# Two-layer transformer on eight cores: expert slabs gathered in two parts, with five changes of order and buffering beside it

## What was changed

Five changes of order and buffering: in attention B the projections alternate between two PSUM buffers and the turn of a unit follows one unit later in the prologue; the cosine and sine tables are fetched in the join before; the weights of attention A's q and k are fetched after those of v have landed, k first; in a join ScalarE evacuates turned tiles and values at the start of its iteration; the feed-forward's first matrix is fetched in the third join, once that join's own weights are there. Beside them, a slab is gathered in two parts, from two tables of weights and with a semaphore each.

```diff
 # attention B
-            cosf, sinf = [K.sb(es, f"{tag}_{n}", [128, T], BF16) for n in ("cos", "sin")]
+            cosf, sinf, tab_ld = swap
...
-                        if rope and u > 0:
-                            t.wait_ge(*qk_out(u))
-                        if not rope and u > 1:
-                            t.wait_ge(*qk_out(u - 1))
-                    mm = t.matmul(pj[0 if rope else u % 2][:], w[...
+                        if u > 1:
+                            t.wait_ge(*(t2_done if rope else qk_out)(u - 1))
+                    mm = t.matmul(pj[u % 2][:], w[...
...
                 def turn(u):
                     t.wait_ge(*qk_out(u + 1))
-                    if u > 0:
-                        t.wait_ge(*t2_done(u))
-                    t.matmul(pj[1][:], K.swapb[:], raw[u % 2][:], start=True, stop=True).then_inc(sw_done.h, 1)
+                    t.matmul(pj[u % 2][:], K.swapb[:], raw[u % 2][:], start=True, stop=True).then_inc(sw_done.h, 1)
...
                 for u in range(unit_end[0]):
                     for dt in range(NDT):
                         project(u * NDT + dt)
-                    if rope:
-                        turn(u)
+                    if rope and u > 0:
+                        turn(u - 1)
+                if rope:
+                    turn(unit_end[0] - 1)
...
-                if rope:
-                    g.dma_start(out=cosf[:], in_=swap[0]).then_inc(tab_ld.h, 16)
-                    g.dma_start(out=sinf[:], in_=swap[1]).then_inc(tab_ld.h, 16)
 # head of attention A
                 g.dma_start(out=values[0][:], in_=values[1]).then_inc(wv_ld.h, 16)
+                V.ones(g)
+                g.wait_ge(*wv_ld(1))
                 for tile, source, sig in fetch:
                     g.dma_start(out=tile[:], in_=source).then_inc(sig.h, 16)
-                V.ones(g)
 # joins
+                    if late:
+                        g.wait_ge(*w_ld(1))
+                    for tile, source, sig in late:
+                        g.dma_start(out=tile, in_=source).then_inc(sig.h, 16)
...
             def _(s):
                 for k in range(NTT + (5 if values is None else 8)):
+                    i = k - 5
+                    if 0 <= i < NTT:
+                        s.wait_ge(*tr_done(i + 1))
+                        s.activation(out=feature_cols(dst, i), in_=as_blocks(ptr[i % 2]),
+                                     func=AF.Identity).then_inc(out_done.h, 1)
+                    i = k - 8
+                    if i >= 0 and values is not None:
+                        s.wait_ge(*V.mm(i + 1))
+                        out, pv = V.place(i)
+                        s.activation(out=out, in_=pv, func=AF.Identity).then_inc(V.out.h, 1)
                     i = k - 1
...
-                    i = k - 5
...
 # experts
                         if n >= NS:
+                            g.wait_ge(*g3_mm(2 * (n - NS) + 2))
+                        else:
+                            g.wait_ge(*w_ld[s](1))
+                        g.indirect_dma_start(out=wsl[s][:, 0:8192], out_offset=None, in_=w13,
+                                             in_offset=bass.IndirectOffsetOnAxis(ap=w_idx[:, n:n + 1], axis=0),
+                                             bounds_check=rows, oob_is_err=False).then_inc(w_ld[s].h, 16)
+                        if n >= NS:
                             g.wait_ge(*sl_done(n - NS + 1))
                         else:
-                            g.wait_ge(*w_ld[s](1))
-                        g.indirect_dma_start(out=wsl[s][:], out_offset=None, in_=w123,
+                            g.wait_ge(*w2_ld[s](1))
+                        g.indirect_dma_start(out=wsl[s][:, 8192:SLABW], out_offset=None, in_=w2,
                                              in_offset=bass.IndirectOffsetOnAxis(ap=w_idx[:, n:n + 1], axis=0),
-                                             bounds_check=rows, oob_is_err=False).then_inc(w_ld[s].h, 16)
+                                             bounds_check=rows, oob_is_err=False).then_inc(w2_ld[s].h, 16)
...
             def down(t, n):
                 j, s = n // NS, n % NS
+                t.wait_ge(*w2_ld[s](j + 2))
                 t.wait_ge(*g_done(2 * n + 2))
 # feed-forward
-                for f in range(4):
-                    g.dma_start(out=wi[:, f * 8192:(f + 1) * 8192], in_=W["wiT"][:, f * 8192:(f + 1) * 8192]
-                                ).then_inc(wi_ld[f].h, 16)
```

More of the change, by code:

```diff
@@ L235, in stage_attention @@
         pj = [K.ps(es, f"{tag}_pj{i}", [128, CH]) for i in range(2)]
-        tab_ld, wo_ld = K.gsig("tab_ld"), wo[2]
+        wo_ld = wo[2]
         pj_done, qk_out, sw_done, t2_done, t1_done = [
@@ L260, in project @@
                     if dt == 0:
-                        if rope and u > 0:
-                            t.wait_ge(*qk_out(u))
-                        if not rope and u > 1:
-                            t.wait_ge(*qk_out(u - 1))
-                    mm = t.matmul(pj[0 if rope else u % 2][:], w[:, dt * width + o * 128:dt * width + (o + 1) * 128],
+                        if u > 1:
+                            t.wait_ge(*(t2_done if rope else qk_out)(u - 1))
+                    mm = t.matmul(pj[u % 2][:], w[:, dt * width + o * 128:dt * width + (o + 1) * 128],
                                   U[:, dt * T + c * CH:dt * T + (c + 1) * CH], start=(dt == 0), stop=(dt == NDT - 1))
@@ L336, in bring @@
                             v.wait_ge(*t1_done(u - 1))
-                        v.tensor_copy(out=raw[u % 2][:], in_=pj[0][:]).then_inc(qk_out.h, 1)
+                        v.tensor_copy(out=raw[u % 2][:], in_=pj[u % 2][:]).then_inc(qk_out.h, 1)
                     else:
@@ L342, in sine @@
                     c = units[u][2]
+                    if u == 0:
+                        v.wait_ge(*tab_ld(2))
                     v.wait_ge(*sw_done(u + 1))
@@ L345, in sine @@
                         v.wait_ge(*turned(u - 1))
-                    v.tensor_tensor(out=t2[u % 2][:], in0=pj[1][:], in1=sinf[:, c * CH:(c + 1) * CH],
+                    v.tensor_tensor(out=t2[u % 2][:], in0=pj[u % 2][:], in1=sinf[:, c * CH:(c + 1) * CH],
                                     op=ALU.mult).then_inc(t2_done.h, 1)
@@ L360, in _ @@
                 ends = [s for s in range(NSTEP) if last_of_chunk(s)]
-                if rope:
-                    v.wait_ge(*tab_ld(2))
                 for u in range(unit_end[0]):
                     bring(u)
-                    if rope:
-                        sine(u)
+                    if rope and u > 0:
+                        sine(u - 1)
+                if rope:
+                    sine(unit_end[0] - 1)
                 for s in range(NSTEP):
@@ L420, in _ @@
                 normalise(PAIRS * NCH - 1)
-        K.end(tab_ld, 2 if rope else 0)
+        if rope:
+            K.end(tab_ld, 2)
         for q, n in ((pj_done, NU), (qk_out, NU), (sw_done, NU * rope), (t2_done, NU * rope), (t1_done, NU * rope),
@@ L604, in stage_join @@
 def stage_join(K, tag, xin, xnew, dst, src=None, weight=None, base=None, moe=None, u_rows=None, rms_w=None, values=None,
-               fetch=()):
+               fetch=(), late=()):
     nc = K.nc
@@ L1177, in stage_route, with stage_moe @@
             K.end(q, n)
-def stage_moe(K, hrow, w123, wsl, w_ld, w_idx, x_idx, ys):
+def stage_moe(K, hrow, w13, w2, wsl, w_ld, w2_ld, w_idx, x_idx, ys):
     nc = K.nc
@@ L1340, in stage_moe @@
             K.end(w_ld[s], NB + 1)
+            K.end(w2_ld[s], NB + 1)
         for i in range(NX):
@@ L1423, in stage_router, with stage_ffn @@
             K.end(q, n)
-def stage_ffn(K, U, xam, W, xin, xout):
+def stage_ffn(K, U, xam, W, wi, wi_ld, xin, xout):
     nc = K.nc
@@ L1431, in stage_ffn @@
     with contextlib.ExitStack() as es:
-        wi = K.sb(es, "D_wi", [128, NF * 1024], BF16)
         wo = K.sb(es, "D_wo", [128, NF * 1024], BF16)
@@ L1441, in stage_ffn @@
         P = Pipe(K, es, "DO")
-        wi_ld = [K.gsig(f"wi_ld{i}") for i in range(4)]
         wo_ld, bt_ld, bias_ld = K.gsig("wo_ld"), K.gsig("bt_ld"), K.sig("bias_ld", 16)
@@ L1816, in build_fused_program @@
                         "ln1": [128, D], "ln2": [128, D], "cosF": [128, T], "sinF": [128, T],
-                        "w123": [NEXP * NS * 128, SLABW]})
+                        "w13": [NEXP * NS * 128, 8192], "w2": [NEXP * NS * 128, 4096]})
     WC = weights("c_", {"wkT": sq, "wvT": sq, "wrT": sq, "woT": sq, "vecs_pp": [128, 5 * NDT]})
@@ L1838, in build_fused_program @@
             wv = K.sb(es_t, "A_wv", [128, NDT * D], BF16)
-            stage_ln_head(K, "A1", xin, U, (wv, WA["wvT"], vp), ((wq, WA["wqT"], wq_ld), (wk, WA["wkT"], wk_ld)))
+            stage_ln_head(K, "A1", xin, U, (wv, WA["wvT"], vp), ((wk, WA["wkT"], wk_ld), (wq, WA["wqT"], wq_ld)))
         stage_attention(K, "A", U, wq, wk, vp, attn_o, (wq_ld, wk_ld), (wo, WA["woT"], wo_ld))
@@ L1846, in build_fused_program @@
```

(28 more changed lines are left out.)

## The computation

```python
x = x + _layernorm(_L0_attn_ref(_layernorm(x), q_heads, k_heads, v_heads, output_proj))   # 16 heads, causal
x = x + _layernorm(_L0_ffn_ref(_layernorm(x), ln1_w, ln2_w, wqkv, wo, gate_w, w13, w2))
x = x + _layernorm(_L1_attn_ref(_layernorm(x), ...))      # W_k, W_v, W_r, the WKV scan, W_o
x = x + _layernorm(_L1_ffn_ref(_layernorm(x), ...))       # relu(x wi + lora of the top-1 expert) wo

def _L0_ffn_ref(x, ...):                 # grouped attention with rope, then 8 experts, top 2
    h = _rmsnorm(x, ln1_w)
    ...                                  # q, k turned by cos and sin, 4 key heads for 16 heads
    x = x + jnp.einsum('bso,ho->bsh', attn, wo)
    h = _rmsnorm(x, ln2_w).reshape(-1, HID)
    topw, topi = jax.lax.top_k(rprobs, TOPK)
    ...
    for e in range(E):
        w1, w3 = w13[e, :FFN], w13[e, FFN:]
        g = jax.nn.silu(h @ w1.T) * (h @ w3.T)
        out = out + jnp.einsum('tf,hf->th', g, w2[e]) * wfull[:, e:e + 1]
    return x + out.reshape(B, S, HID)
```

## Where the time went without the edit

| what | value |
|---|---|
| median of 3 runs | 3836.05 us |
| profiled execution, time / span of its slowest core (4) | 3828.28 / 3826.7 us |
| spans of the eight cores | 3766.7 to 3826.7 us |
| TensorE matmul, busy | 2797.3 us (73%) |
| VectorE, ScalarE, GpSimd, busy | 1411.1, 1288.3, 688.8 us |
| expert stage, 1427 to 2622 us of the span | TensorE 1032 busy of 1195 us, granted clock 0.93 |
| attention A, 200 to 665 us | TensorE 360 busy of 465 us, clock 0.91 |
| attention B, 850 to 1300 us | TensorE 328 busy of 450 us, clock 0.83 |
| feed-forward, 3330 to 3826 us | TensorE 473 busy of 496 us, clock 0.98 |

### One profiled run, no edit

How to read it: one execution, slowest core, us unless ns; L and a number is a source line. 1 busy time by engine, 2 the same in 40 slices (tenths; PEclk the granted TensorE clock), 3 DMA queues, 4 the chain that set the end, 5 groups by cost and what they waited for, 6 DMA issues and landing times. The chain is left out here.

```text
span 3826.7 us, 46168 instructions; the slowest of 8 cores (3766.7 to 3826.7 us)
## 1 busy us (share of the span) xinstructions
PE 2797.3 (73%) x16114; PEld 1473.0 (38%) x16360; DVE 1411.1 (37%) x1695; ACT 1288.3 (34%) x1722; POOL 688.8 (18%) x679
## 2 busy tenths in 40 slices
PE   4999965477777729788877888994126735589998
PEld 2333322222222327566655665773012312233343
DVE  3465654345455431111111111114878866010111
ACT  3467743355456311011100111112564535212221
POOL 1133320144343011011100101111115530000000
PEclk9999987788888869989988998997558869799999
DMA  6100034400000671886397548105701123640011
GB/s 156 23 1 1 1 88 144 105 1 1 1 1 1 202 176 33 150 151 127 79 169 137 105 94 159 41 28 187 275 17 18 24 58 143 121 110 23 34 45 39
DMA packets 69566, 312.38 MB, mean 82 GB/s; under 512 B 16608, under 2 KB 17504, under 8 KB 63328
## 3 DMA queue, kind: packets, MB, share of 16 engines
q0 software_dynamic: 28736, 169.75, 24.3%
q1 hardware_dynamic: 40608, 139.66, 10.4%
HBM read 774.23 MB, written 78.64 MB: 223 GB/s over the span
## 5 line engine op out<-in xcount | busy, mean ns | idle before, releaser
L1265 PE MATMUL M_pg<-M_xT,M_w 128*128 128x256 bf16 x2944 | 391.6, 292 | 159.4 <-DMA M_w<-b_w,B_widx 159.4
L1293 ACT ACTIVATE M_gs<-M_pg 128x512 f32<-128x512 f32 x184 | 109.8, 597 | 949.0 <-PE M_pg L1265 949.0
L1321 DVE TENSOR_TENSOR M_g<-M_gs,M_pg 128x512 bf16<-128x512 f32 x184 | 126.5, 688 | 804.2 <-PE M_pg L1275 804.2
L1265 PEld LDWEIGHTS M_pg<-M_xT,M_w 128*128 128x128 bf16 x2944 | 301.9, 104 | 225.7 <-issue 168.1
L1275 PE MATMUL M_pg<-M_xT,M_w 128*128 128x256 bf16 x2944 | 364.5, 279 | 0.0
L327 ACT ACTIVATE B_E<-B_pss 128x1024 bf16<-128x1024 f32 (+1 forms) x320 | 276.6, 896 | 194.2 <-PE B_pss L307 192.5
L1244 PE MATMUL M_py<-M_w,M_g 128*128 128x512 bf16 x1381 | 312.9, 379 | 4.8
L327 ACT ACTIVATE A_E<-A_pss 128x1024 bf16<-128x1024 f32 (+1 forms) x320 | 274.1, 899 | 112.3 <-PE A_pss L307 111.0
L1275 PEld LDWEIGHTS M_pg<-M_xT,M_w 128*128 128x128 bf16 x2944 | 295.4, 100 | 42.5
L1226 POOL DMA_INDIRECT M_w<-b_w,B_widx x92 | 91.5, 995 | 1020.4 <-PE M_py L1244 996.9
L1481 PE MATMUL D_psi<-D_U,D_wi 128*128 128x512 bf16 x1000 | 242.0, 382 | 24.3 <-DMA D_wi<-d_wiT 22.9
(11 more groups left out here) (280 smaller groups left out, 3932.6 us busy)
## 6 DMA issues: line engine op xcount, KB each, us to landing
xm<-J_x SPq DMA_DIRECT2D x48, 512.0 KB, 3.0
ys<-M_yo SPq DMA_DIRECT2D x46, 512.0 KB, 3.7
J_x<-xm SPq DMA_DIRECT2D x32, 512.0 KB, 5.0
M_w<-b_w POOLq DMA_DIRECT2D x4, 3072.0 KB, 33.3
A_x<-xin SPq DMA_DIRECT2D x16, 512.0 KB, 4.9
J_x<-xin SPq DMA_DIRECT2D x16, 512.0 KB, 6.3
res<-J_u SPq DMA_DIRECT2D x16, 512.0 KB, 5.0
B_r<-res SPq DMA_DIRECT2D x16, 512.0 KB, 6.2
```

Of the source, the lines that this page charges most:

```text
L1265: mm = t.matmul(pg[2 * m % 3][:, f * BT:(f + 1) * BT], wsl[s][:, dt * 512 + (2 * fp + f) * 128:dt * 512 + (2 * fp + f + 1) * 128], xT[j % ...
L1293: s.activation(out=gs[m % 2][:], in_=pg[2 * m % 3][:], func=AF.Silu).then_inc(sil_done.h, 1)
L1321: v.tensor_tensor(out=gb[n % 2][:, (m % 2) * 512:(m % 2 + 1) * 512], in0=gs[m % 2][:], in1=pg[(2 * m + 1) % 3][:], op=ALU.mult).then_inc(g ...
```

## Expected

TensorE was taken to carry the kernel, its matmuls 2797 of 3827 us. Its waits were priced one by one: 120, 50, 45, 15, 35 and 10 sum to 275, of which 265 were taken, giving 3572 us, range 3510 to 3650.

## Measured

The edit saved 4.3% of the run time.

The changed kernel takes 3672.59 us (median of 10 runs) against 3835.3 us (10 runs of the kernel before beside it): a ratio of 0.9574, 95% interval 0.9552 to 0.9597, so 163 us less where 264 us were forecast. The profiled execution took 3655.56 us with a span of 3653.8 us on its slowest core, core 4 again.

A forecast was written before the change was run, and what follows sets the result against it.

The forecast's parts named there:

- The expert stage: 120 us forecast: Expert stage: some 105 us from shorter waits for slabs of weights, some 15 us from the clock after fewer waits.
- The forecast of 105 us: Expert stage, TensorE's waits for slabs: about 17 of 23 us saved at each of seven changes of expert.
- a start of w1 and w3 one slab (11 us) earlier: Expert stage: gathering w1 and w3 as soon as their products end starts the queue about 11 us earlier.
- a third of 20 us for a w2 part that nobody waits for: Expert stage: w2 of the last slab, a third of 20 us, need not have landed when its first products start.
- the 15 us forecast: Expert stage: fewer waits slow fewer first matmuls (3.18 or 3.52 us, about 1.9 at full clock), some 15 us back.
- The feed-forward: 35 us forecast: Feed-forward: weights arrive during the third join, 22.9 us; with a shorter second-matrix wait and warmer start, 35 in all.
- its rival for a slower kernel: Split gathers slow the queue, 168 us more; early weights crowd the third join by 60; kernel near 3900 us; slower: 0.02.
- The first join: 50 us forecast: First join: about ten tiles wait 7.8 us each for values, third join's 2.7; ScalarE's new order lifts that, 50 us.
- Attention B: 60 us forecast with the tables: Rotary attention: 45 us from the second buffer and a better clock, and 15 from tables fetched early.
- 15 were booked for it: Rotary attention: cosine and sine tables fetched early, 15 us.
- booked at 45 us: Rotary attention: waits of 58.7 us for VectorE's copy go with the second buffer; with a better clock, 45 us.
- The rest, head and tails of the joins: 10 us forecast: The head and the tails of the joins: 10 us less.

## Review

### Why the prediction was wrong in size

The forecast was 264 us less; measured were 163 us less, 172.9 in the two traces of the slowest core. The expert stage, the first join, attention B and the feed-forward all gained, and by the waits that were named; the sum failed in the size of four of its five terms.

**The main cause of what was measured.** The largest part of the 172.9 us is the slabs gathered in two parts: w1 and w3 are asked for earlier, and their products no longer wait until w2 of the same slab has landed too. The expert stage gave 76.5 us, attention B 58.9, the first join 32.8 and the feed-forward's early weights about 10 (26.5 less in router and feed-forward, 16.6 more in the third join). The first is shown by its undoing: with whole slabs, and everything else changed, the stage was back at 1193.9 us (1194.7 before, 1118.2 after; as a mean over eight cores 1158.4, 1154.9 and 1091.8).

**The expert stage: 120 us forecast, 76.5 had.** The queue does limit a change of expert, as the prediction had it: the slabs that TensorE waits for start 15 to 22 us apart before and after, where it needs 11. The forecast of 105 us rested on a start of w1 and w3 one slab (11 us) earlier, and on a third of 20 us for a w2 part that nobody waits for. The step that failed is the start. GpSimd issues its gathers in the order of the program, and the gather of w1 and w3 of slab n stands behind the w2 gather of slab n-1, which waits for the last product of another slab, and, at the first slab of a block, behind two gathers of token rows. At one change it left 27.5 us ahead of its first product where it left 21.0 us ahead before; an 11 us earlier start would be 32. With w1 and w3 held back to the old start, the waits for slabs were 100.8 us as a mean over the eight cores, with the early start 82.3, with whole slabs 131.8: so the late w2 part brought 31 us and the early start 18.5 (15 us on the six cores that are steadiest), where about 40 and 65 were forecast (6.7 and 11 of 17.7 us per change, scaled to the 105; seven times 17 would even be 119). The other test is the order itself: with the gather of w1 and w3 put one place ahead of the w2 gather, and the token rows behind, it left 34.7 us ahead, the waits fell to 49.4 us on core 4, 110 less than before and near the 105 forecast (as a mean over the eight cores from 128.9 to 41.4, 87.5 less), and the kernel came to 0.940 of the time before, not 0.957. The Trainium skill says in "DMA: Bandwidth & Descriptors", Anatomy of one DMA, that "any semaphore wait happens on the issuing sequencer before dispatch"; the trace agrees: a gather whose buffer was free left only after another gather's wait. Put ahead of it, it left 3.5 us before that gather (1407.13 and 1410.58 us), and the two gathers of token rows, 2.5 us of issue, made up most of the rest of the 7.2 us between 27.5 and 34.7; that split is read from the two timelines, no run moved one without the other. A smaller error: changes were counted as seven equal ones, but two of them follow each other without a pause in one burst, and its waits fell only from 47.8 to 40.0 us (31.4 in the kernel with the new order of issue, where one wait or none is left at each of the others). The clock gave more than the 15 us forecast: the same matmuls of the stage took 24 us less (1069.0 against 1044.7 us in the groups of lines), at a granted clock of 0.96 instead of 0.93.

**The feed-forward: 35 us forecast, 10 had.** The wait for the first matrix (22.9 us) and the one for the second (11.3) went as forecast, but 8.5 us of waiting for D_bt, a load that is still made at the start of the feed-forward, came up behind them: router and feed-forward gave 26.5 us. What was left out of the sum is the price in the third join. One load of x there took 22.7 us to land (median 3.8 us), ScalarE waited 12.67 us for it, and TensorE 14.4. These are the load and ScalarE's wait in the changed kernel, the first line a summary of one line of SyncE's issues:

```profile
DMA to landing us min/median/max: 3.6/3.8/22.7
```

```profile
3031.48 1.15 ACT L787 ACTIVATE J_x<-J_x,J3p_nb 128x1024 f32<-128x1024 f32 x1 [12.67 <-DMA J_x<-xm]
```

In the first 57 us of that join the DMA engines were 0.98 busy, 0.30 with the fetch put back into the feed-forward. There the join took 128.9 us instead of 143.0, no load of x in its loop took more than 6.2 us to land, and TensorE's longest wait for VectorE was 3.4 us; router and feed-forward took 27.8 us more. Over the eight cores the early fetch nets 7.5 us. The prediction had named this crowding, at 60 us, only in its rival for a slower kernel; it was there at 16.6 us, and it belonged in the sum. The Trainium skill, "DMA: Bandwidth & Descriptors", Issuing engines are not separate DMA queues, says that copies started by different engines run on the same 16 DMA engines and interleave; the 22.7 us of a load on SyncE's queue beside GpSimd's fetch agree with it.

**The first join: 50 us forecast, 32.8 had.** The cause was right: with ScalarE's old order alone put back, the wait for values was 66.8 us again and the join about 200 us long (199.0 us, 159.8 with the new order, same core). The term was the wait of a tile for its values (7.8 us) above the third join's 2.7, for ten tiles. The trace of before has eight tiles with that wait (7.8 to 8.1 us), which would make 41. And when that wait fell from 66.8 to 8.2 us, the wait of the output projection for VectorE rose in this join from 26.8 to 50.6 us: 0.2 us or nothing in the tiles whose values waited before, 3.2 to 3.4 us in nearly every tile after. The clock has a part too. TensorE is idle over a third of the time, and in most tiles its 16 matmuls take 5.1 to 5.3 us, in some 3.6. Two neighbouring tiles (window, length, busy us of the engines, granted clock, DMA share, GB/s):

```profile
608.35:616.50 8.15, 4.93 (x35) 2.72 (x33) 5.78 (x12) 4.28 (x10) 0.00 (x0) 1.00 0.42 123
616.50:626.34 9.84, 6.41 (x34) 3.16 (x33) 5.79 (x12) 5.41 (x11) 0.00 (x0) 0.83 0.69 217
```

The same loop takes 8.15 us at a granted clock of 1.00 and 9.84 at 0.83. That leaves 1.4 us to the 6.8 of the third join, which has no values and fewer VectorE operations; which of these holds them was not tried.

**Attention B: 60 us forecast with the tables, 58.9 had.** The waits of projections and turns for VectorE fell from 76.1 to 33.6 us, a wait of 9.6 us among them that ended when VectorE had the tables (15 were booked for it). The granted clock of the stage rose from 0.83 to 0.88, and the same matmuls took 18.5 us less:

```profile
739.00:1263.00 524.00, 381.02 (x1608) 121.03 (x1640) 250.36 (x240) 277.91 (x321) 219.73 (x243) 0.83 0.04 7
```

```profile
708.00:1173.00 465.00, 362.56 (x1608) 117.67 (x1638) 249.92 (x240) 277.55 (x321) 218.54 (x241) 0.88 0.03 5
```

So waits and clock, booked at 45 us, gave about 51 (33 and 18.5), and the tables 9.6 instead of 15: that the sum of 60 came out so near is in part luck. The waits for the copy went, as forecast, but 12.9 us more of waiting before turns and 12.9 for another VectorE operation came up in their place. No run changed this part alone; that the buffers and the tables did it is read from the two traces.

**The rest, head and tails of the joins: 10 us forecast, none had.** Head and attention A took 1.6 us more on the slowest core (1.8 less as a mean of eight); the second join gave 2.6, and the wait for the third join's weights rose from 48.8 to 55.1 us.

### What to carry to other kernels

A gather can start only when every wait ahead of it in its engine's program has passed: to price an earlier start, read the issuing engine's timeline, list what stands ahead of the instruction, and put the gather with the earliest condition first. A prefetch moved into a stage that lives from its own loads is to be priced there too, with both signs in the sum. And where one wait in a loop over three engines is taken away, ask which wait holds the loop next, and at what clock, before the whole of it is booked.

### What the runs showed of the hardware

Two parts of a slab cost no more than one: the four slabs of an expert took 74 to 79 us on core 4 in both forms (from 0.97 to 1.0 of the DMA engines' time, at 175 GB/s), although the number of gathers doubled. The windows of one burst, before and after:

```profile
1533.00:1614.00 81.00, 57.16 (x422) 41.84 (x425) 10.82 (x15) 6.99 (x11) 7.92 (x8) 0.91 0.97 175
```

```profile
1436.00:1515.00 79.00, 63.80 (x470) 46.60 (x475) 11.74 (x17) 7.59 (x12) 14.96 (x16) 0.94 0.99 176
```

Gathers issued close together started late here: the first packets of a slab flowed 2.0 us after its issue when it was issued alone, and 5.1 us after it when it followed three other gathers within 4 us (first packets at 1535.1 and 1441.5 us of the traces). From 1437.6 to 1443.0 us the same queue moved packets of 4096 bytes, those of the token rows issued ahead of it. So of the 6.5 us by which the gather left earlier only 3.4 reached the DMA engines.
